# Layer 1 attention: values as weights for two heads at once, turned scores streamed, outputs turned back

## What was changed

The product with the values is now made for two heads at once. The values (128 tokens by 64 channels) are the weights, one head on columns 0 to 63 of TensorE and the other on 64 to 127, and each head's turned scores are streamed, 256 columns at a time. The result has channels on the partitions. ScalarE copies it to SBUF (128x256), and TensorE turns it back with two transposes a pair, two slots later. One bank holds four heads of both tiles, and VectorE divides twice a batch, four heads of both tiles at a time, instead of once a batch in two instructions. The turned scores have four buffers instead of two.

```diff
-        self.p, self.pt, self.o = work.ring(2), work.ring(2), work.ring(2)
+        self.p, self.pt, o = work.ring(2), work.ring(3), work.take(2 * GW)
+        self.o = [o[:, 0:GW], o[:, GW:2 * GW]]
+        self.both_o = o.rearrange("p (i h d) -> p i h d", i=2, d=L1_DH)
...
+        self.pt.append(spare.take(GW))
+        self.o_turned = spare.take(SEQ)
...
     def scalar_turned_scores(self, a, on, n):
...
-            on.wait_ge(s["l1_pv"], n - 1)
-            a.activation(self.pt[n % 2], self.b_turn[:, :], ACT.Copy).then_inc(s["l1_pt_act"], 1)
-
-    def tensor_times_v(self, pe, on, n):
-        s, bt, h = self.k.sem, n // L1_H, n % L1_H
-        on.wait_ge(*self.turned_scores(n))
+            on.wait_ge(s["l1_pv"], n // 2 - 1)
+            a.activation(self.pt[n % 4], self.b_turn[:, :], ACT.Copy).then_inc(s["l1_pt_act"], 1)
+
+    def tensor_times_v(self, pe, on, pair):
+
+        s, bt = self.k.sem, 2 * pair // L1_H
+        on.wait_ge(*self.turned_scores(2 * pair))
+        on.wait_ge(*self.turned_scores(2 * pair + 1))
         on.wait_ge(s["l1_add"], 4 * (6 * bt + 5) + 4)
-        if h == 0:
-            on.wait_ge(s["l1_o"], 2 * bt)
-        c = slice(h * L1_DH, (h + 1) * L1_DH)
+        on.wait_ge(s["l1_pv_act"], pair - 1)
+        for jc in range(2):
+            for half in range(2):
+                n, r = 2 * pair + half, half * L1_DH
+                c = slice(n % L1_H * L1_DH, (n % L1_H + 1) * L1_DH)
+                last = mm(pe, self.b_pv[r:r + L1_DH, pair % 2 * SEQ:(pair % 2 + 1) * SEQ], self.acc_v[(2 * bt + jc) % 4][:, c],
+                          self.pt[n % 4][:, jc * SEQ:(jc + 1) * SEQ], first=jc == 0, last=jc == 1)
+        last.then_inc(s["l1_pv"], 1)
+
+    def scalar_by_channel(self, a, on, pair):
+        s = self.k.sem
+        on.wait_ge(s["l1_pv"], pair + 1)
+        on.wait_ge(s["l1_back"], pair)
+        a.activation(self.o_turned, self.b_pv[:, pair % 2 * SEQ:(pair % 2 + 1) * SEQ], ACT.Copy).then_inc(s["l1_pv_act"], 1)
+
+    def tensor_back(self, pe, on, pair):
+
+        s, quarter = self.k.sem, pair // 2
+        on.wait_ge(s["l1_pv_act"], pair + 1)
+        on.wait_ge(s["l1_o"], quarter)
         for i in range(2):
-            for jc in range(2):
-                last = mm(pe, self.b_o[i][:, c], self.pt[n % 2][:, jc * SEQ + i * P:jc * SEQ + (i + 1) * P],
-                          self.acc_v[(2 * bt + jc) % 4][:, c], first=jc == 0, last=jc == 1)
-        last.then_inc(s["l1_pv"], 1)
-
-    def vector_outputs(self, v, on, bt):
-        s = self.k.sem
-        on.wait_ge(s["l1_exp"], 2 * L1_H * (bt + 1))
-        v.reciprocal(self.rs[bt % 2], self.rs[bt % 2]).then_inc(s["l1_inverse"], 1)
-        on.wait_ge(s["l1_inverse"], bt + 1)
-        on.wait_ge(s["l1_pv"], L1_H * (bt + 1))
+            at = i * SEQ + pair % 2 * P
+            last = pe.transpose(self.b_o[:, at:at + P], self.o_turned[:, i * P:(i + 1) * P], self.k.ident)
+        last.then_inc(s["l1_back"], 1)
+
+    def vector_outputs(self, v, on, quarter):
+        s, (bt, half) = self.k.sem, divmod(quarter, 2)
+        sums = self.rs[bt % 2][:, half * L1_H:(half + 1) * L1_H]
+        heads4 = slice(half * L1_H // 2, (half + 1) * L1_H // 2)
+        on.wait_ge(s["l1_exp"], L1_H * (quarter + 1))
+        v.reciprocal(sums, sums).then_inc(s["l1_inverse"], 1)
+        on.wait_ge(s["l1_inverse"], quarter + 1)
+        on.wait_ge(s["l1_back"], 2 * (quarter + 1))
         on.wait_ge(s["l1_kept"], 10 * bt)
-        for i in range(2):
-            v.tensor_tensor(heads(self.o[i]), heads(self.b_o[i][:, :]),
-                            self.sums(bt)[:, :, i].unsqueeze(2).to_broadcast([P, L1_H, L1_DH]), ALU.mult).then_inc(s["l1_o"], 1)
+        v.tensor_tensor(self.both_o[:, :, heads4, :], self.b_o.rearrange("p (i h d) -> p i h d", i=2, d=L1_DH),
+                        sums.rearrange("p (h i) -> p i h", i=2).unsqueeze(3).to_broadcast([P, 2, L1_H // 2, L1_DH]),
+                        ALU.mult).then_inc(s["l1_o"], 1)
...
-            if (n := self.attended(slot, 8)) is not None:
-                self.tensor_times_v(pe, on, n)
+            if (n := self.attended(slot, 8)) is not None and n % 2 == 1:
+                self.tensor_times_v(pe, on, n // 2)
+            if (n := self.attended(slot, 10)) is not None and n % 2 == 1:
+                self.tensor_back(pe, on, n // 2)
...
+            if (n := self.attended(slot, 8)) is not None and n % 2 == 1:
+                self.scalar_by_channel(a, on, n // 2)
...
-            if (n := self.attended(slot, 9)) is not None and n % L1_H == L1_H - 1:
-                self.vector_outputs(v, on, n // L1_H)
+            if (n := self.attended(slot, 11)) is not None and n % 4 == 3:
+                self.vector_outputs(v, on, n // 4)
```

More of the change, by code:

```diff
@@ L1245 @@
 L1_PIECES = -(-L1_E * L1_DH // P)
-L1_SPARE = (4384, 4384 + 2 * L1_PIECES * P)
+L1_SPARE = 4384
 def heads(ap):
@@ L1278, in __init__ @@
         self.turned = [[[work.take(GW) for _ in range(2)] for _ in range(2)] for _ in range(2)]
-        self.p, self.pt, self.o = work.ring(2), work.ring(2), work.ring(2)
+        self.p, self.pt, o = work.ring(2), work.ring(3), work.take(2 * GW)
+        self.o = [o[:, 0:GW], o[:, GW:2 * GW]]
+        self.both_o = o.rearrange("p (i h d) -> p i h d", i=2, d=L1_DH)
         self.kept, self.at = work.ring(2), work.ring(2, L1_PIECES * P)
-        self.heads_mixed = Arena(k.regions[0], L1_SPARE[1], L1_SPARE[0]).ring(2, L1_PIECES * P)
+        spare = Arena(k.regions[0], REGION_WORDS[0], L1_SPARE)
+        self.heads_mixed = spare.ring(2, L1_PIECES * P)
+        self.pt.append(spare.take(GW))
+        self.o_turned = spare.take(SEQ)
         self.fo, self.mixed = work.take(GW), work.ring(2)
@@ L1286, in __init__ @@
         b = k.bank
-        self.b_prod, self.b_turn, self.b_score, self.b_o, self.b_misc = b[0:2], b[2], b[3:5], b[5:7], b[7]
+        self.b_prod, self.b_turn, self.b_score, self.b_pv, self.b_o, self.b_misc = b[0:2], b[2], b[3:5], b[5], b[6], b[7]
         k.signals("l1_small", "l1_big", "l1_decay", "l1_sq", "l1_rec_mm", "l1_rstd", "l1_xr", "l1_gate", "l1_u", "l1_b",
@@ L1290, in __init__ @@
                   "l1_add", "l1_turn_mm", "l1_turned", "l1_score_mm", "l1_max", "l1_exp", "l1_pt_mm",
-                  "l1_pt", "l1_pt_act", "l1_pv", "l1_inverse", "l1_o", "l1_kept", "l1_over", "l1_comb_turn", "l1_at",
+                  "l1_pt", "l1_pt_act", "l1_pv", "l1_pv_act", "l1_back", "l1_inverse", "l1_o", "l1_kept", "l1_over", "l1_comb_turn", "l1_at",
                   "l1_comb_out", "l1_fo", "l1_silu", "l1_gated")
@@ L1520, in vector_product @@
             if kind == 2:
-                on.wait_ge(s["l1_pv"], L1_H * (bt - 1))
+                on.wait_ge(s["l1_pv"], L1_H // 2 * (bt - 1))
             else:
@@ L1622, in vector_turned_scores @@
             on.wait_ge(s["l1_pt_mm"], n + 1)
-            on.wait_ge(s["l1_pv"], n - 1)
-            v.tensor_copy(self.pt[n % 2], self.b_turn[:, :]).then_inc(s["l1_pt"], 1)
+            on.wait_ge(s["l1_pv"], n // 2 - 1)
+            v.tensor_copy(self.pt[n % 4], self.b_turn[:, :]).then_inc(s["l1_pt"], 1)
     def scalar_turned_scores(self, a, on, n):
@@ L1629, in scalar_turned_scores @@
             on.wait_ge(s["l1_pt_mm"], n + 1)
-            on.wait_ge(s["l1_pv"], n - 1)
-            a.activation(self.pt[n % 2], self.b_turn[:, :], ACT.Copy).then_inc(s["l1_pt_act"], 1)
-    def tensor_times_v(self, pe, on, n):
-        s, bt, h = self.k.sem, n // L1_H, n % L1_H
-        on.wait_ge(*self.turned_scores(n))
-        on.wait_ge(s["l1_add"], 4 * (6 * bt + 5) + 4)
-        if h == 0:
-            on.wait_ge(s["l1_o"], 2 * bt)
-        c = slice(h * L1_DH, (h + 1) * L1_DH)
-        for i in range(2):
-            for jc in range(2):
-                last = mm(pe, self.b_o[i][:, c], self.pt[n % 2][:, jc * SEQ + i * P:jc * SEQ + (i + 1) * P],
-                          self.acc_v[(2 * bt + jc) % 4][:, c], first=jc == 0, last=jc == 1)
-        last.then_inc(s["l1_pv"], 1)
@@ L1646, in vector_outputs @@
-    def vector_outputs(self, v, on, bt):
-        s = self.k.sem
-        on.wait_ge(s["l1_exp"], 2 * L1_H * (bt + 1))
-        v.reciprocal(self.rs[bt % 2], self.rs[bt % 2]).then_inc(s["l1_inverse"], 1)
-        on.wait_ge(s["l1_inverse"], bt + 1)
-        on.wait_ge(s["l1_pv"], L1_H * (bt + 1))
+            on.wait_ge(s["l1_pv"], n // 2 - 1)
+            a.activation(self.pt[n % 4], self.b_turn[:, :], ACT.Copy).then_inc(s["l1_pt_act"], 1)
[3 more added lines that the diff above has]
+        on.wait_ge(*self.turned_scores(2 * pair + 1))
+        on.wait_ge(s["l1_add"], 4 * (6 * bt + 5) + 4)
+        on.wait_ge(s["l1_pv_act"], pair - 1)
[6 more added lines that the diff above has]
+        last.then_inc(s["l1_pv"], 1)
```

## The program it belongs to

```python
q = jnp.einsum('bthed,bthe->bhtd', q5, sd_g)      # H, E, DH = 8, 5, 64
k = jnp.einsum('bthed,bthe->bhtd', k5, ss_g)
v = jnp.einsum('bthed,bthe->bhtd', v5, ss_g)
attn = jax.nn.softmax(jnp.einsum('bhid,bhjd->bhij', q * scale, k), axis=-1)
out = jnp.einsum('bhij,bhjd->bihd', attn, v)      # the step that is changed
o5 = jnp.einsum('bthd,dm->bthm', out, Wo).reshape(b, t, H, E, DIM)
return jnp.einsum('bthem,bthe->btm', o5, md)
```

## Where the time went without the edit

| | |
|---|---|
| median of 3 runs (lowest to highest) | 2710.15 us (2707.26 to 2719.02) |
| profiled execution, its own time | 2712.04 us |
| profiled execution, span and granted TensorE clock | 2710.2 us, 0.931 |
| TensorE (PE) busy | 2429.9 us, 90% |
| VectorE (DVE) busy | 1813.2 us, 67% |
| ScalarE (ACT) busy | 1299.8 us, 48% |
| GpSimd (POOL) busy | 1242.1 us, 46% |

### Its profile

One profiled execution on the slowest core, in us unless ns is written; L12 is line 12 of the kernel. 1 busy time (PEld: TensorE's weight loads), 2 busy tenths in 40 slices (PEclk: granted clock), 3 DMA queues, 4 the chain that ended last, 5 costly groups with the idle time before them and its releaser, 6 DMA issues.

```text
span 2710.2 us, 39422 instructions
## 1 busy us (share of the span) xinstructions
PE 2429.9 (90%) x13864; PEld 1570.2 (58%) x13864; DVE 1813.2 (67%) x3844; ACT 1299.8 (48%) x3393; POOL 1242.1 (46%) x1120
## 2 busy tenths in 40 slices
PE   6688799999999999997899999999989689898888
PEld 3476345555555555555555666666545467676776
DVE  5777576777767677764588878887665755564723
ACT  4576524343343434433356676766556334454433
POOL 1653066677777667774167343341000722333431
PEclk7799699999999999997799999999999887989888
DMA  4464300000000000000941332222101450212113
GB/s 173 143 201 140 98 1 1 1 1 1 1 1 1 1 1 1 1 1 5 246 97 54 85 83 74 80 81 58 32 1 45 122 150 22 65 34 60 42 40 102
DMA packets 189333, 158.82 MB, mean 59 GB/s; under 512 B 101408, under 2 KB 168480, under 8 KB 188320
## 3 DMA queue, kind: packets, MB, share of 16 engines
q1 hardware_dynamic: 166352, 90.25, 12.3%
q0 software_dynamic: 22784, 66.05, 8.0%
HBM read 126.49 MB, written 59.51 MB: 69 GB/s over the span
## 4 chain that ended last, share of the span: by engine, by line
PE 37%; DVE 7%; ACT 4%; POOL 2%; issue 2%; DMA 1%; SPq 0%; ACTq 0%; DVEq 0%; POOLq 0%
PE bank L65 32%; PE bank L2153 4%; POOL noted_rows L589 2%; DVE work L2088 1%; ACT work L2114 1%; ACT L3351 1%; DVE weights_odd L3465 1%; DVE weights_odd L3467 1%; DVE work L3413 0%; ACT weights_odd L3077 0%; DVE work L2132 0%; PE bank L3024 0%; DVE work L3616 0%; DMA chunk_grams<-work 0%; PE bank L672 0%
## 5 line engine op out<-in xcount | busy, mean ns | idle before, releaser
L1535 POOL TENSOR_TENSOR work<-work 128x512 f32<-128x512 f32 x384 | 488.8, 1273 | 302.3 <-DVE work L1527 282.3
L65 PE MATMUL bank<-work 64*128 64x256 f32 (+5 forms) x4384 | 595.1, 353 | 30.1 <-ACT work L3391 8.8
L65 PE MATMUL bank<-weights_odd,normed_channels 128*128 128x512 f32 (+2 forms) x1088 | 509.7, 576 | 53.0 <-DVE work L1527 52.5
L65 PEld LDWEIGHTS bank<-work 64*128 64x128 f32 (+4 forms) x4384 | 415.9, 171 | 234.1 <-issue 145.3
L2114 ACT ACTIVATE work<-bank,work 128x256 f32<-128x256 f32 x512 | 235.5, 472 | 225.3 <-DVE work L2101 225.3
L1527 DVE TENSOR_TENSOR work<-bank,work 128x512 f32<-128x512 f32 x360 | 244.7, 687 | 113.0 <-PE bank L65 101.7
L65 PEld LDWEIGHTS bank<-weights_odd,normed_channels 128*128 128x128 f32 x1088 | 175.8, 193 | 180.0 <-DVE work L1527 99.7
L1602 ACT ACTIVATE work<-bank,work 128x256 f32<-128x256 f32 x256 | 118.8, 469 | 297.3 <-DVE work L1589 297.1
L599 POOL DMA_INDIRECT weights_even<-in_L_Wx,expert_slots x112 | 113.7, 1015 | 250.6 <-PE bank L672 186.3
L65 PE MATMUL bank<-work,weights_odd 128*128 128x512 f32 (+2 forms) x520 | 199.6, 506 | 23.1 <-ACT work L3376 9.0
L2088 DVE TENSOR_REDUCE work<-bank 128x2 f32<-128x512 f32 x256 | 164.7, 684 | 72.7 <-PE bank L65 72.6
(11 more groups left out here) (355 smaller groups left out, 4228.7 us busy)
## 6 DMA issues: line engine op xcount, KB each, us to landing
filter_matrices<-in_L_filters SPq DMA_DIRECT2D x24, 512.0 KB, 8.0
work<-filter_matrices SPq DMA_DIRECT2D x16, 768.0 KB, 4.9
weights_even<-noted_rows SPq DMA_DIRECT2D x56, 132.0 KB, 2.2
noted_rows<-in_empty SPq DMA_DIRECT2D x11, 660.0 KB, 9.4
noted_rows_in<-in_empty SPq DMA_DIRECT2D x8, 660.0 KB, 10.2
weights_odd<-noted_rows_in SPq DMA_DIRECT2D x40, 132.0 KB, 2.2
work<-token_rows SPq DMA_DIRECT2D x16, 256.0 KB, 3.3
token_rows_out<-in_zeros SPq DMA_DIRECT2D x6, 640.0 KB, 18.3
```

The source lines that it names most:

```text
L65: return pe.matmul(out, lhsT, rhs, start=first, stop=last, skip_group_check=True)
L1535: gp.tensor_tensor(self.sum_of(p), self.sum_of(p), self.product_of(p), ALU.add).then_inc(s["l1_add"], 1)
```

## A guess before measuring

TensorE was taken to bound layer 1's steady part, busy 187.33 of 200 us. Saving 24 us less 8 us given back made 16 us net: 2694 us, 2684 to 2709 at 8 in 10.

## Measured

Change in run time: +0.83%.

The changed kernel takes 2727.25 us (median of 10 runs, 2722.41 to 2742.59), the kernel before 2707.13 us (2701.8 to 2719.02): ratio 1.0083, 95% interval 1.0061 to 1.0104, some 20 us slower. The profiled execution took 2721.25 us (span 2717.7 us, mean granted clock 0.932).

A forecast was written before the change was run, and what follows sets the result against it.

The forecast's parts named there:

- What the change saves on TensorE: Values step of layer 1: a pair of heads falls from 1.68 to 1.30 us, 64 pairs, 24 us at most.
- the new block's price: Values product for a pair in layer 1: 1.01 us start to start, read from the same shape in layer 2.
- The two return transposes: TensorE turning a pair's result back in layer 1: 0.29 us, from four transposes taking 0.58 us in layer 2.
- The cost of the stall: First division of a batch, VectorE waiting for GpSimd's masking: charged 4 us in all.
- The length of the wait: VectorE's stall at the first division of a batch: about 1 to 2 us, 15 times.
- What slack and banks take of it: Division stall in layer 1: VectorE has slack and two product banks cover part, so 4 us is charged.
- The clock: TensorE's granted clock in layer 1: read as 0.99 before; no term for a change in it.
- The hop over ScalarE and the tail: Return transposes catching ScalarE behind a table load, and the longer tail after the last product: 2 to 4 us together.
- The forecast's way to be slower: Return-transpose waits of 32 us plus a division stall of 8 us give 2726 us; slower had chance 0.08.
- That the saving would be paid out once nothing new is in the way: Work off TensorE in layer 1 should mostly come off the time, some becoming idle; 16 us net.

## Review

### Why the prediction was wrong

The forecast was 2694 us, a gain of 16 us; the kernel became 20 us slower. The main cause is a wait that the change brings. The first division of each batch overwrites the outputs of the batch before, and VectorE must wait until GpSimd has masked them for the last time: 36.1 us in 15 stalls. Behind seven of the stalls TensorE runs out of product banks and stands idle for 2.30 us, and behind five of these seven pauses its clock falls to half for some 3 us. With that division moved three slots later the kernel took 2702.57 us, with a second set of output buffers 2707.00 us, and with the wait alone put into the kernel before 2732.69 us, where the kernel before, timed beside all three, took 2709.0 us.

**What the change saves on TensorE: 24 us forecast, 22 us measured.** From VectorE's first expert product of layer 1 to its last, length less idle time less loss at the lower clock is 836.1 us before and 814.0 us after, 22 us less, and the other six traces fall into the same two levels (835.2 us with the old block, 810.8 to 816.2 us with the new one). Reading the new block's price from the same shape in layer 2 held: 1.01 us a pair in both. The two return transposes, put at 0.29 us, take 0.22 us. The Trainium skill, TensorE: Matmul & The Clock Gate, Part 3 (packing small matmuls by row and column tiling), says that products whose outputs lie on different column groups run at the same time. The trace agrees: four products of 256 columns take 1.01 us on two halves of the columns, and, in a run with added matmuls, 1.72 us with weights over all 128 columns.

**The cost of the stall, put at 4 us: wrong, and this is the step that failed.** The forecast had the wait itself nearly right (1 to 2 us, 15 times) but held that VectorE's slack and two product banks would take most of it, and gave the clock no term at all. With the division three slots later the stretch of products lost 16 us of idle time (74.2 to 58.1 us) and 12 us of lower clock (30.3 to 18.7 us), 28 us where the sum had 4; with a second set of output buffers it lost 14 and 6.5 us (to 60.1 and 23.8 us), 21 us in all. Three parts of that step can be judged by themselves.

*The length of the wait: too short.* The division was placed a slot ahead of a maximum at 821.49 us, so that the wait until 821.62 us looked like 1 to 2 us. In VectorE's order it comes right behind the product of its own slot. The timeline of the kernel before, VectorE and GpSimd, has that product at 818.27 us, and nothing more of VectorE's until 820.02 us:

```profile
817.86 2.67 POOL L1535 TENSOR_TENSOR work<-work 128x512 f32<-128x512 f32 x2
...
818.27 0.69 DVE L1527 TENSOR_TENSOR work<-bank,work 128x512 f32<-128x512 f32 x1
...
820.02 0.75 DVE L1402 SCALAR_TENSOR_TENSOR work<-bank,weights_odd,work 128x512 f32<-128x512 f32 x1 [1.06 <-PE bank L65]
```

So VectorE would have been at the division at 818.27 + 0.69 = 818.96 us, and the masking ended at 821.62 us: 2.66 us, less 0.19 us for the reciprocal ahead of the division, which is what the changed kernel shows (2.47 us). The mean over 15 stalls is 2.4 us. This alone would have changed the sum little: the sum charged 4 of some 22 us of stalls (15 of 1.5 us), and by the same share 36.1 us would have been charged with 6 or 7.

*What slack and banks take of it: true for half of the stalls, wrong for the other half.* A share of 73% busy says nothing about a stall that comes all at once. At seven places TensorE has 3.60 us of work that does not need VectorE, and a stall of 2.46 us costs it less than 0.1 us. At seven others a stall of 2.47 us becomes a pause of 2.30 us, and 7 x 2.30 = 16 us is the idle time that goes when the stall goes. Against the kernel before, idle time rose by 74.2 - 54.0 = 20 us; the remaining 4 us are spoken of below.

*The clock: not in the sum at all.* The loss at the lower clock rose from 13.2 to 30.3 us. That it follows the pauses is shown by the changed kernel with its 36.1 us of stalls left in and 37.8 us of throwaway matmuls (products of the identity, whose results are overwritten) put where TensorE would have paused: its clock stays at 1.00 between 440 and 1200 us, and it takes 2703.84 us, 23 us less than without that added work. These matmuls fill two more pauses beside that of the stall, so the 23 us are not the stall's alone. Its part is 6.5 to 12 us by the two kernels without it, and five falls of 1.7 us stand directly behind its pauses; behind the other two pauses there are 11 falls with the stall, and 9 and 12 in the two kernels without it. The Trainium skill, TensorE: Matmul & The Clock Gate, section on HAM oscillation, describes a pattern of this kind: a wait that returns in every tile lets the clock fall back each time, so that each burst of matmuls begins slow. The trace agrees in part: the product of a pair of heads with the values behind such a pause takes 1.97 us instead of 1.08, but only five of the seven pauses have a fall behind them, and they are of 2.30 us where the waits of the page's example are of 3 to 5 us.

**The hop over ScalarE and the tail: rightly priced at almost nothing.** TensorE waited for these copies 1.4 us in all, and the tail behind the last product became 2 us longer. The forecast's way to be slower had the right size (2726 us) by luck, for it went by the wrong path: it charged the hop with 32 us and the division with 8.

**That the saving would be paid out once nothing new is in the way: only in part.** With the stall removed the kernel is 0.15% faster than before (0.9985, interval 0.9965 to 1.0004), not the 0.6% of the forecast, and the interval includes no gain at all. In the profiled execution 15 us came off the stretch of products, with 4 us more of idle time and 5.5 us more lost at the lower clock than before. The idle time shows how: TensorE, having less work, comes earlier to places where another engine is behind. Ahead of the product numbered 45 in every 60 expert products it waits 2.44 us for VectorE instead of 1.84, and at seven places it waits 1.32 us for a copy of ScalarE instead of 0.69 (9.2 us in all instead of 4.9). Over all timed runs of the kernel with the later division the median granted clock is 0.9285 against 0.935. Which stretches lose the remainder in the runs without a profile stays open.

### What to carry to other kernels

When a change moves an instruction earlier in an in-order engine, list every buffer it overwrites and find the exact point of that engine's order in the old trace; the stall is the other engine's end less the end of the instruction just ahead of that point, not the start of the one behind. Then ask, stall by stall, what work TensorE has at that moment that does not need the stalled engine; the busy share does not answer that. A stall that leaves TensorE idle for two microseconds costs more than two microseconds, since the clock can fall behind it; look at the granted clock in stretches of 1 us around it. Length less idle time less loss at the lower clock separates work saved from time lost, and shows whether a change did its own part.

### What the runs showed of the hardware

- Adding 37.8 us of throwaway matmuls to a kernel made it 23 us faster (2727.25 to 2703.84 us), because they stood in TensorE's pauses. With 12 us of the same 37.8 us just behind a pause instead, the kernel took 2726.40 us.
- Pauses of 2.30 and 2.45 us were followed by some 3 us at 0.50 of the clock, in which an expert product of 1.02 us took up to 2.08 us. Not every pause was: of 13 pauses of 1.83 to 2.40 us in layer 1 of the kernel before, five were followed by a fall. Where the pauses were filled and none was longer than 1.32 us, there was no fall between 440 and 1200 us.
- The time of one kernel moves with its granted clock: of ten runs of the kernel with the later division, the fastest has 0.936 (2693.22 us) and the slowest 0.925 (2713.65 us).
